# A gated delta-rule block: preparing the recurrence in two time slices

## The edit

Norm, transposes, projections and head-major rows go by time slice: all batches' first 128 steps first, then the other 128, in blocks of four batches. Only the first slice is prepared ahead of the loop. The second slice's preparation is spread over chunks 1 to 22 on VectorE and ScalarE, and stands after groups 0 and 4 on GpSimd, with one part ahead of its loop. Decayed keys of the first slice get tiles of their own. The query products of distance 0 of the second half move from VectorE to GpSimd. The weights of the output projection move to chunks 29 to 32. The padding rows are stored after the head-major transfers instead of ahead of them, from other tiles.

```diff
-    PC = 4
-    CT = NT // PC
+    PC = 2
+    BB = HB // PC
+    NB = NTIME * NHALF * PC
...
+    SCH = NCH // NTIME
...
+    LOOK = (1, 9)
+    PREP = (2, 13)
+    W_AT = (0, 4)
+    Q_AT = 4
+    AT_ROWS_GA = 6
+    AT_WOG = NCH // 2 - 3
...
             for g in range(NG):
+                if g == AT_ROWS_GA:
+                    gate_columns()
...
+            def weigh_values(h, s):
+                pool.wait_ge(sem("beta_ready", h), s + 1)
+                if h == 1 and s == 1:
+                    pool.wait_ge(sem("xnt_ps"), NB)
+                beta = slice_vectors(h, s)[0]
+                pool.tensor_tensor(slice_rows(X_[h], s)[:, :, 0:HD], RAW[h][:, :, 2, :].rearrange("p d t -> p t d"), over(beta), ALU.mult)\
                     .then_inc(sem("uw_started", h), 1)
...
+            for h in range(NHALF):
+                weigh_values(h, 0)
+                weigh_keys(h, 0)
+                decay_keys(h, 0)
+            for h in range(NHALF):
+                queries(h, 0)
+                decay_queries(h, 0)
+                weigh_values(h, 1)
 
             for g in range(PG):
                 for h in range(NHALF):
                     make_products(pool, g, h)
+                if g in W_AT:
+                    weigh_keys(W_AT.index(g), 1)
+                if g == Q_AT:
+                    for h in range(NHALF):
+                        queries(h, 1)
+                        decay_keys(h, 1)
+                        decay_queries(h, 1)
...
-                if g == 0:
-                    act.wait_ge(sem("k_decayed", h), 1)
+                if g % (NG // 2) == 0:
+                    act.wait_ge(sem("k_decayed", h), g // (NG // 2) + 1)
+                keys = KE[h] if g < NG // 2 else K_[h]
...
+                for h in range(NHALF):
+                    if n == LOOK[h]:
+                        squares_of_keys(h, 1)
+                    if n == LOOK[h] + 1:
+                        gates(h, 1)
+                    if n == PREP[h] + 1:
+                        key_roots(h, 1)
+                    if n == PREP[h] + 2:
+                        copy_queries(h, 1)
...
+            def substitute(h, s, j):
+                X4 = slice_rows(X_[h], s).rearrange("p (n i) d -> p n i d", i=C)
+                if j == 0:
+                    dve.wait_ge(sem("uw_started", h), 2 * (s + 1))
...
+            def weigh_columns(q):
+
+                if q == 0:
+                    dve.wait_ge(sem("wo_in"), 16 * 4)
+                    landed(dve, 1, 1)
+                    dve.wait_ge(sem("staged"), 2 * NHALF * NG // 2)
+                dve.wait_ge(sem("ga_ps"), q + 1)
...
+            for h in range(NHALF):
+                key_norms(h, 0)
+                unit_keys(h, 0)
+                decay_factors(h, 0)
                 for d in range(1, C):
...
+                    key_products(h, 0, d)
                 for j in range(C - 1):
...
+                    substitute(h, 0, j)
...
+                for h in range(NHALF):
+                    if n == PREP[h]:
+                        key_norms(h, 1)
+                    if n == PREP[h] + 2:
+                        unit_keys(h, 1)
+                    if n == PREP[h] + 3:
+                        decay_factors(h, 1)
+                    if n == PREP[h] + 4:
+                        key_products(h, 1, 1)
+                    if n == PREP[h] + 5:
+                        key_products(h, 1, 2)
+                        key_products(h, 1, 3)
+                    if n == PREP[h] + 8:
+                        substitute(h, 1, 0)
+                    if n == PREP[h] + 9:
+                        substitute(h, 1, 1)
+                        substitute(h, 1, 2)
+                if AT_WOG <= n < AT_WOG + 4:
+                    weigh_columns(n - AT_WOG)
```

More of the change, by code:

```diff
@@ L79, in adaln_block @@
         big = sb("big", [P, 12288])
-        RAW = big[:, 0:6144].rearrange("p (d x t) -> p d x t", d=HD, x=3)
-        TMP = big[:, 6144:9216]
-        QKV = big[:, 9216:12288].rearrange("p (r b x t) -> p r b x t", r=2, b=2, x=3)
+        RAW = [big[:, r * 3072:(r + 1) * 3072].rearrange("p (d x t) -> p d x t", d=HD, x=3) for r in range(2)]
+        TMP = big[:, 6144:7680]
+        L = big[:, 7680:8192].rearrange("p (n a) -> p n a", n=SCH)
+        QK = big[:, 8192:8960]
+        QKV = big[:, 9216:12288].rearrange("p (r b x t) -> p r b x t", r=2, b=BB, x=3)
         W1 = big[:, 0:E * F2].rearrange("p (e f) -> p e f", e=E)
@@ L268, in over, with slice_vectors, slice_rows, block_of @@
         def over(v):
-            return v.unsqueeze(2).broadcast_to([P, N, HD])
+            return v.unsqueeze(2).broadcast_to([P, P, HD])
+        def slice_vectors(h, s):
+            return [SM[h][:, i, s * P:(s + 1) * P] for i in range(8)]
+        def slice_rows(tile, s):
+            return tile[:, s * P:(s + 1) * P, :]
+        def block_of(k):
+            s, i = divmod(k, NHALF * PC)
+            h, pc = divmod(i, PC)
+            return s, h, pc
+        def landed(queue, s, h):
+            for pc in range(PC):
+                queue.wait_ge(sem(f"raw_in{s}{pc}_", h), 32 * BB)
         @block.sync
@@ L276, in _, with load_x @@
             sp.dma_start(WM[:, :, :], wmod.rearrange("d (j f) -> d j f", j=6)).then_inc(sem("wm_in"), 16)
+            def load_x(i):
+                s, q = divmod(i, 4)
+                rows = X[:, :, :].rearrange("p (b s) d -> p s b d", s=NTIME)[:, s, 4 * q:4 * q + 4, :]
+                sp.dma_start(rows, x_t.rearrange("p (b s) d -> p s b d", s=NTIME)[:, s, 4 * q:4 * q + 4, :]).then_inc(sem(f"x_in{i}"), 16)
             for i in range(4):
-                sp.dma_start(X[:, 4 * i:4 * i + 4, :], x_t[:, 4 * i:4 * i + 4, :]).then_inc(sem(f"x_in{i}"), 16)
+                load_x(i)
             for i, w in enumerate((Wq, Wk, Wv)):
@@ L290, in _ @@
             sp.dma_start(RB[:, :], router_b.rearrange("(a e) -> a e", a=1).broadcast_to([P, E])).then_inc(sem("wo_in"), 16)
+            for k in range(NB):
+                s, h, pc = block_of(k)
+                if s == 1 and pc == 0:
+                    sp.wait_ge(sem("q_raw", h), 1)
+                    sp.wait_ge(sem("raw_used"), h + 1)
+                    sp.wait_ge(sem("uw_started", h), 1)
+                sp.wait_ge(sem("proj_evac"), 4 * (k + 1))
+                for i in range(BB):
+                    b = BB * pc + i
+                    sp.dma_start(RAW[h][b * H:(b + 1) * H, :, :, :], QKV[:, k % 2, i, :, :]).then_inc(sem(f"raw_in{s}{pc}_", h), 16)
+                    sp.dma_start(SM[h][b * H:(b + 1) * H, 0:2, s * P:(s + 1) * P], BFT[0:2 * H, k % 2, i, :]).then_inc(sem(f"raw_in{s}{pc}_", h), 16)
@@ L292, in _ @@
             sp.wait_ge(sem("const_set"), 1)
             for s in range(NTIME):
-                sp.dma_start(sorted_h[s].rearrange("(n p) d -> p n d", p=P), PADS[:, :, :]).then_inc(sem("padded", s), 16)
+                rows = sorted_h[s].rearrange("(n p) d -> p n d", p=P)
+                sp.dma_start(rows[:, :, 0:D], ZERO[:, :].unsqueeze(1).broadcast_to([P, NF, D])).then_inc(sem("padded", s), 16)
+                with nc.allow_non_contiguous_dma(reason="places of the padding rows"):
+                    sp.dma_start(rows[:, :, D:D1], PLACES[:, :].unsqueeze(2)).then_inc(sem("padded", s), 16)
@@ L296, in _ @@
             for h in range(NHALF):
[L297 to L308, removed]
@@ L351, in turn_rows @@
             def turn_rows(k):
-                h, pc = divmod(k, PC)
-                pe.wait_ge(sem("xn_ready", h), CT * (pc + 1))
+                s, h, pc = block_of(k)
+                pe.wait_ge(sem("xn_ready", s), HB * h + BB * (pc + 1))
                 if k >= 2:
-                    pe.wait_ge(sem("ht_evac"), 2 * (k - 1))
+                    pe.wait_ge(sem("ht_evac"), BB * (k - 1))
                 elif k == 0:
                     pe.wait_ge(sem("ct_ready"), 1)
-                for i in range(CT):
-                    m = pe.transpose(bank[(0, 7)[k % 2]][:, i * P:(i + 1) * P], XN[h][:, pc * CT + i, :], ID[:, :])
+                for i in range(BB):
+                    m = pe.transpose(bank[(0, 7)[k % 2]][:, i * P:(i + 1) * P], XN[s][:, HB * h + BB * pc + i, :], ID[:, :])
                 m.then_inc(sem("xnt_ps"), 1)
             def project(k):
-                pe.wait_ge(sem("ht_evac"), 2 * (k + 1))
+                pe.wait_ge(sem("ht_evac"), BB * (k + 1))
                 if k == 0:
@@ L379, in _, with gate_columns @@
             turn_rows(0)
-            for k in range(NHALF * PC):
-                if k + 1 < NHALF * PC:
+            for k in range(NB):
+                if k + 1 < NB:
                     turn_rows(k + 1)
                 project(k)
[L386 to L393, removed]
+            def gate_columns():
+                for b in range(B):
+                    if b == 0:
+                        pe.wait_ge(sem("ht_evac"), BB * NB)
+                        pe.wait_ge(sem("proj_evac"), 4 * NB)
+                        pe.wait_ge(sem("gate_ready"), 1)
```

(165 more changed lines are left out.)

124 lines of the change are left out of this document (47 added, 77 removed).

## What the kernel has to compute

```python
# x: 16 batches x 256 steps x 128; 16 heads of width 8
h = layernorm(x) * (1 + ca) + sa                  # ca, sa, ga, cb, sb, gb from c and wmod
q = silu(h @ Wq); k = silu(h @ Wk); v = h @ Wv    # per head
k = k * rsqrt(sum(k * k) + 1e-12)
beta = 2 * sigmoid(h @ Wbet); a = sigmoid(h @ Wf)
def step(S, inp):                                 # 256 steps, one after the other
    Sd = a * S
    u = v - k @ Sd
    Sn = Sd + beta * outer(k, u)
    return Sn, q @ Sn
o = rms_normalised(o) * norm_w
x = x + ga * (o @ Wo)
h = layernorm(x) * (1 + cb) + sb
x = x + gb * (expert_of_8(h) * max_probability)   # a router picks one expert per row
```

## Baseline

| what | value |
|---|---|
| time, median of 3 runs | 632.16 us (631.02 to 635.75) |
| profiled execution: time, span | 634.14 us, 632.6 us |
| VectorE busy | 477.5 us (75%) |
| TensorE matmul busy | 355.7 us (56%) |
| GpSimd busy | 318.5 us (50%) |
| ScalarE busy | 219.9 us (35%) |
| VectorE busy in 30 to 60 us | 1.5 of 30 us |
| squares of the first half's keys (L713) start | 60.23 us |

### One profiled run, no edit

One profiled execution on the slowest core, in us unless ns is written; L12 is line 12 of the kernel. 1 busy time (PEld: TensorE's weight loads), 2 busy tenths in 40 slices (PEclk: granted clock), 3 DMA queues, 4 the chain that ended last, 5 costly groups with the idle time before them and its releaser, 6 DMA issues.

```text
span 632.6 us, 7465 instructions
## 1 busy us (share of the span) xinstructions
PE 355.7 (56%) x1923; PEld 267.5 (42%) x1923; DVE 477.5 (75%) x1190; ACT 219.9 (35%) x481; POOL 318.5 (50%) x387
## 2 busy tenths in 40 slices
PE   3856223000000446756546456862988999999990
PEld 2322112000000446756546446861666666665660
DVE  5800699999999999999999999964467553447733
ACT  2724811600003545545534323121333433333330
POOL 2000369985994837676849740574111257332231
PEclk9978567555555767877866875785999999999996
DMA  9996089000006500000004000012410012232105
GB/s 227 167 117 73 1 105 111 1 1 1 0 0 233 166 1 1 1 1 1 1 1 67 1 1 1 1 43 63 93 34 26 27 39 80 60 105 79 51 18 145
DMA packets 38984, 33.87 MB, mean 54 GB/s; under 512 B 4272, under 2 KB 33472, under 8 KB 38944
## 3 DMA queue, kind: packets, MB, share of 16 engines
q1 hardware_dynamic: 36448, 28.27, 23.9%
q0 software_dynamic: 2496, 5.13, 2.5%
HBM read 14.21 MB, written 10.26 MB: 39 GB/s over the span
## 4 chain that ended last, share of the span: by engine, by line
DVE 32%; POOL 23%; issue 22%; PE 11%; DMA 6%; ACT 4%; SPq 1%; POOLq 0%; DVEq 0%; ACTq 0%
POOL prod_o L242 9%; POOL sorted_h L628 5%; POOL placed_y L650 5%; PE bank L515 4%; DMA prod_o<-ph 4%; POOL prod_o L247 3%; DVE X L993 3%; DVE big L991 3%; DVE U L1031 2%; DVE S L1045 2%; DVE big L967 2%; DVE prod_o L977 2%; PE bank L535 2%; DVE XN L903 1%; DVE K L1135 1%
## 5 line engine op out<-in xcount | busy, mean ns | idle before, releaser
L403 PE MATMUL bank<-prod_o,ID 128*128 128x128 f32 x512 | 86.2, 337 | 180.0 <-POOL prod_o L247 117.1
L403 PEld LDWEIGHTS bank<-prod_o,ID 128*128 128x128 f32 x512 | 80.1, 246 | 181.5 <-POOL prod_o L247 117.7
L242 POOL TENSOR_TENSOR prod_o<-Q,S 128x256 f32<-128x256 f32 x120 | 92.3, 800 | 75.9 <-PE bank L407 44.7
L650 POOL DMA_INDIRECT placed_y<-Q,place x46 | 44.8, 973 | 114.7 <-DVE Q L1203 112.6
L515 PE MATMUL bank<-big,Q 128*128 x184 | 95.2, 614 | 2.6 <-issue 1.7
L754 ACT ACTIVATE p<-S,GAM 128x64 f32<-128x64 f32 x126 | 49.6, 410 | 80.7 <-DVE S L1045 80.7
L1045 DVE TENSOR_REDUCE S<-p 128x64 f32<-128x320 f32 x126 | 57.7, 521 | 0.0
L833 ACT ACTIVATE S<-bank 128x512 f32<-128x512 f32 x46 | 27.5, 598 | 82.8 <-PE bank L515 82.8
L1031 DVE TENSOR_REDUCE U<-p 128x32 f32<-128x288 f32 x128 | 54.2, 486 | 0.0
L373 PE MATMUL bank<-ph,WP 128*128 128x512 f32 x48 | 32.0, 820 | 37.2 <-ACT big L704 36.0
L535 PE MATMUL bank<-big,S 128*128 x368 | 49.5, 278 | 3.5 <-DVE Q L1189 2.9
(11 more groups left out here) (201 smaller groups left out, 729.7 us busy)
## 6 DMA issues: line engine op xcount, KB each, us to landing
big<-big SPq DMA_DIRECT2D x16, 384.0 KB, 10.0
big<-in_L_ffn_w_dram SPq DMA_DIRECT2D x1, 4096.0 KB, 13.1
sorted_h<-big SPq DMA_DIRECT2D x2, 1483.5 KB, 16.4
Q<-sorted_h SPq DMA_DIRECT2D x46, 64.5 KB, 2.0
X<-in_L_attn_x_dram SPq DMA_DIRECT2D x8, 256.0 KB, 4.8
X<-Q SPq DMA_DIRECT2D x32, 64.0 KB, 2.4
K<-placed_y SPq DMA_DIRECT2D x8, 256.0 KB, 3.1
out_dram<-X SPq DMA_DIRECT2D x8, 256.0 KB, 2.3
```

The costliest lines, as they stand in the source:

```text
L242: engine.tensor_tensor(slot[:, 0:HD, m, :, :], q, s_, ALU.mult)
L403: pe.matmul(ps, ID[:, :], prod_o[:, k % 2, i, :], start=(i == 0), stop=False, skip_group_check=True)
L650: pool.indirect_dma_start(placed_y[g // NF], bass.IndirectOffsetOnAxis(ap=place[:, g:g + 1], axis=0), YS[:, g % YR, :], None).then_inc(sem ...
```

## Forecast, written ahead of the run

The prediction took VectorE to set the pace before the recurrence and to be full in the loop. Its terms, -92 + 56 + 13 + 21 + 10, gave +8 us: 641 us, range 618 to 660.

## Measured

The kernel now needs 3.5% more time.

The kernel became slower: 654.33 us (653.04 to 657.72, 10 runs) against 632.66 us for the kernel before, timed beside it (630.01 to 635.75, 10 runs). The ratio is 1.0349, 95% interval 1.0324 to 1.0375, or 21.7 us.

A forecast was written before the change was run, and what follows sets the result against it.

The forecast's parts named there:

- The loop starts 92 us earlier: Ahead of the loop: with half the preparation moved behind the start, chunk 0 starts near 103 us, 92 us earlier.
- the first rows: At the start of preparation: the first slice's first half lands near 46 us, when the first pair of blocks landed before.
- The guess of 28 us for a half-slice: Preparation on VectorE: a half-slice, 33 us as a quarter of the preparation, takes 28 us with GpSimd idler.
- The second slice comes back inside the loop for 56 us: In the loop on VectorE: two half-slices of preparation at about 28 us each are paid back, 56 us.
- scattered costs for 10: In the loop: scattered root and staging waits, table loads and doubled fixed costs add 10 us.
- A wait of 13 us at chunk 10: Chunk 10: late second-half gates make substitution wait for GpSimd's value weighing, group 0 and key weighing, about 13 us.
- Waits of 9 and 12 us at chunks 28 and 29: After group 4: GpSimd's query products and decays delay group 8's staging by 9 us and the output weights by 12.
- scattered waits: In the loop: scattered root and staging waits, counted within a 10 us term with table loads and doubled fixed costs.
- The strongest counter-case: Preparation: GpSimd's idleness makes each half-slice cost 22 us; four save 24 us, time about 617 us; no separate chance given.

## Afterwards

### Why the prediction was right in direction and wrong in size

The main cause of the slowdown is that VectorE, which waited less than 1 us in the first 30 chunks of the kernel before, waits 42.9 us for GpSimd in the first 30 chunks of the changed one. Putting the second half's gates at chunk 3 and splitting the query products over groups 2 and 4, with nothing else changed, cut these waits to 9.3 us and the ratio to the kernel before from 1.0349 to 0.9934. The prediction said 641 us, a loss of 8 us: 92 us gained ahead of the loop, against 56 us of work, 34 us of waits for GpSimd and 10 us of scattered costs inside it. Measured were 654.3 us and a loss of 21.7 us. Term by term:

- **The loop starts 92 us earlier.** Measured: 195.8 to 103.9 us, 91.9 us. Right, with small errors that cancel: the first rows landed at 41.1 us and not near 46, but VectorE had its first key squares only at 45.0. (A quarter of the stretch from 60.2 to 194.7 us is 33.6 us, not 33; the sum does not use it.) The guess of 28 us for a half-slice held on average: from 45.0 us the first half took until 70.3 and the second until 102.8, 25.3 and 32.5 us. The first ran mostly while GpSimd idled, the second partly beside GpSimd's decays and queries.
- **The second slice comes back inside the loop for 56 us, and scattered costs for 10.** Chunks 0 to 30 grew by 110.4 us; less the 42.9 us of waits and the 1.1 us of output weights at chunk 29, 66.4 us remain, what the two terms say together. The split was not as forecast: the second slice's 78 instructions on VectorE were busy for 63.3 us, 7 more than 56, and 3 us are left for everything scattered, not 10. The 10 us were to hold the doubled fixed costs too, which lie inside the 63.3 us and weren't measured apart, so how far the sum is right by luck stays open.
- **A wait of 13 us at chunk 10.** Measured 12.5 us, by the chain foretold: late gates, 20.2 us of an idle GpSimd, then value weighing, the products of the first four chunks (group 0) and key weighing. With the gates made at chunk 3 and nothing else changed, this wait was gone and the kernel took 637.44 us (1.0114 of the time before instead of 1.0349).
- **Waits of 9 and 12 us at chunks 28 and 29.** Measured 12.2 and 13.7 us, both at chunk 29 and both behind GpSimd's block of second-slice queries and decays. The mechanism was right, the size 4.9 us short. The block itself was put at 40.5 us (twice 16.5 for the query products and 7.5 for the decays) and took 45.9: the first half's products took 21.7 us, partly beside VectorE's substitutions, and only the second half's the expected 16.3. With the block split over groups 2 and 4 and nothing else changed, the first of the two waits was gone, the second fell to 6.3 us, and the kernel took 640.46 us (1.0173).
- **Left out of the sum.** 4.5 us at chunk 21, where VectorE waits for the second half's weighed keys, which GpSimd makes only behind the products of a group (at best among the "scattered waits"); and the sixteen output-weight instructions. These left the preparation, and were thus inside the 92 us gained, but came back in chunks 29 to 32 for some 4.2 us (1.1 us at chunk 29, about 1 us in each of the next three, whose starts lie 3.86 us apart instead of 2.83).

So the step that failed is the sum of what the loop pays back: 100 us were forecast, 113.5 us were measured (110.4, and 3.1 for chunks 30 to 32). The 13.5 us are 8.9 us of waits (42.9 against 34: the query block's mis-sized by 4.9, the one at chunk 21 put at nothing, the one at chunk 10 0.5 shorter), 4.2 us of output weights, whose return was put at nothing, and 0.4 us by which the other two terms together exceed 66. 113.5 less 91.9 gives 21.6 us; the spans of the two profiled executions differ by 20.9 us and the medians by 21.7. The forecast was a small difference of two large sums, 92 and 100 us, so an error of 13.5% in one of them more than doubled the loss.

The strongest counter-case was that GpSimd would be idle enough for each half-slice to cost 22 us, with a time of 617 us. It wasn't: GpSimd was busy for 142.1 of the 196.3 us up to chunk 30, and even the half-slice beside a mostly idle GpSimd took 25.3 us. How much contention there is to lose was measured where no interleaving confuses it: with the whole second slice put ahead of the loop it took VectorE 75 us, and 57 us once GpSimd's query products were left out (a single run). The same 128-element instruction took 2.5 us beside them and 0.29 us without.

Two things that the runs add. Slicing as such is not the loss: with the same slices and the second one prepared ahead of the loop, the kernel took 625.35 us (0.9914 of before). And with its waits shortened the interleaved kernel, at 625.70 us, is no better than that (0.9934). A VectorE that is full in the loop has no hole to hide preparation in; what the slices win lies ahead of it, where VectorE's wait for the first key squares fell from 32.5 to 14.3 us. What of the interleaved kernel's remaining 9.3 us of waits could go was not tried, and the smaller parts of the change (the padding rows, the query products that moved to GpSimd, the output weights) were not run apart.

### What to carry to other kernels

When work is moved between the steps of a loop, follow the program order of the engine that feeds it: one early-placed instruction that needs a late input (here the value weighing, ready at chunk 10) holds everything behind it, and a block of long work put between two groups (here GpSimd's 45.9 us of queries and decays) delays every consumer of the next group. Each of the two misplaced pieces cost 11 to 15 us, and moving a constant or a few lines gave it back. Count what a moved piece costs at its new place as well as what it saves at the old one. And do not count on interleaving onto an engine that is already full: here it gained nothing over doing the same work ahead of the loop (0.9934 against 0.9914 of the time before).

### What the runs showed of the hardware

A VectorE instruction with two SBUF inputs can be held through several GpSimd instructions in a row, not just the one under way. In the changed kernel, at 170.96 us, the multiplication L1085 of VectorE (DVE) took 5.35 us. Alone, with GpSimd (POOL) idle, it took 1.76; groups by form, 60 to 70 us:

```profile
L1085 DVE TENSOR_TENSOR big<-big,X 128x1536 f32<-128x1536 f32 x1 | 1.8, 1759 | 0.0
```

The timeline of the slow one (start us, length us, in brackets the idle time before; x4 is four instructions in one row, and the row at 174.55 holds the last two of the four at 173.88):

```profile
170.88 3.04 POOL L246 TENSOR_TENSOR prod_o<-Q,S 128x256 f32<-128x256 f32 x4
170.96 5.35 DVE L1085 TENSOR_TENSOR big<-big,X 128x1536 f32<-128x1536 f32 x1 [12.55 <-POOL X L634]
173.88 4.34 POOL L251 TENSOR_TENSOR prod_o<-PD,U 128x128 f32<-128x128 f32 x4
174.55 3.67 POOL L251 TENSOR_TENSOR prod_o<-PD,U 128x64 f32<-128x64 f32 x2
176.34 1.76 DVE L1087 TENSOR_TENSOR X<-X,big 128x1536 f32<-128x1536 f32 x1
```

In the extra 3.6 us GpSimd ran six instructions at their ordinary pace: four multiplications in 3.04 us and two more by 174.55. Then the sides changed: GpSimd's next two took 3.67 us, where all four of such a row take 1.19 when nothing holds them, while VectorE did L1085 (1.76 us from 174.55 to its end at 176.31) and a subtraction of 1.76 us. Who is let through next, and why, is not shown.

The Trainium skill, "SBUF — State Buffer", section "Who interferes with whom", says that a VectorE instruction with two SBUF inputs contends with a GpSimd instruction that reads SBUF, while a reduction never does. The trace agrees: VectorE's reduction of 768 elements (L1073) took 955 ns inside a GpSimd multiplication and 954 ns with GpSimd idle.

```profile
56.08 2.74 POOL L634 TENSOR_TENSOR X<-K,sm 128x1024 f32<-128x1024 f32 x1 [6.41 <-DVE GAM L1059]
57.03 0.95 DVE L1073 TENSOR_REDUCE big<-big 128x96 f32<-128x768 f32 x1
...
80.76 0.95 DVE L1073 TENSOR_REDUCE big<-big 128x96 f32<-128x768 f32 x1
```

The loop's own instructions don't suffer either: a chunk without added work took 2.83 us in every kernel, GpSimd busy or not. Its two multiplications read one operand from PSUM (the tiles named bank), and the other two instructions are reductions.
